# Weighted one-hots on ScalarE, batched addresses and early place loads in a graph-network kernel

## What was changed

Three edits are made together.

In `adjacency`, `weighted` moves from DVE to ACT. Instead of comparing again in float32, ACT multiplies the bf16 target one-hots by the edge's weight (four activations with function Copy and a per-partition scale). The new semaphore `s_weighted` counts them. PE's `products` waits for it, ACT's `load` waits for it in place of `s_hot`, and `s_hot` is now raised by the last `destinations` instruction. DVE's own wait on `s_sums` ahead of `weighted` goes with the step.

In `first_places` and `other_places` the test on the kind of group number is dropped, so that the 24 groups written out have their addresses worked out ahead as well. This holds for the gate pass and for the attention passes.

In `add_groups` the 25 numbers are loaded in batches of four (seven batches) behind the scans 2, 8, 14, 20, 26, 32 and 38, without the bounds check at run time, and the 25 copies follow each other.

```diff
@@ adjacency
+        s_weighted = room.sem("s_weighted")
...
                 def load(n, b, first):
                     if not first:
-                        act.wait_ge(s_hot, n - 3)
+                        act.wait_ge(s_weighted, n - 3)
...
+                def weighted(n, b, first):
+                    act.wait_ge(s_hot, n + 1)
+                    for j in range(G):
+                        last = nc.scalar.activation(hd_weighted[:, b % 2, j], hd[:, b, j], ACT.Copy,
+                                                    scale=rec[:, b, j, W - CW:W - CW + 1])
+                    last.then_inc(s_weighted, 1)
...
-                in_turns(act, [(load, 0), (widen, 2), (store_turned, 3)], SLOTS)
+                in_turns(act, [(load, 0), (widen, 2), (weighted, 2), (store_turned, 3)], SLOTS)
...
                 def products(n, b, first):
                     pe.wait_ge(s_wide, n + 1)
+                    pe.wait_ge(s_weighted, n + 1)
...
                 def destinations(n, b, first):
                     for j in range(G):
-                        v.tensor_scalar(hd[:, b, j], mem["iota_bf"][:], column(b, j, DL), None, ALU.is_equal)
-
-                def weighted(n, b, first):
-                    if past(n, 2):
-                        dve.wait_ge(s_sums, n - 1)
-                    for j in range(G):
-                        last = v.tensor_scalar(hd_weighted[:, b % 2, j], mem["iota"][:], column(b, j, DL),
-                                               column(b, j, W), ALU.is_equal, ALU.mult)
+                        last = v.tensor_scalar(hd[:, b, j], mem["iota_bf"][:], column(b, j, DL), None, ALU.is_equal)
                     last.then_inc(s_hot, 1)
...
-                in_turns(dve, [(sources, 0), (add_up(0), 2), (destinations, 0), (add_up(1), 2), (weighted, 0),
-                               (add_up(2), 2), (add_up(3), 2)], SLOTS)
+                in_turns(dve, [(sources, 0), (add_up(0), 2), (destinations, 0), (add_up(1), 2), (add_up(2), 2), (add_up(3), 2)], SLOTS)
@@ first_places, other_places
-    if not isinstance(n, int):
-        for j in range(2):
-            for base in mem["table_d_at"]:
-                pe.to_reg(at[j] * 2 + base)
+    for j in range(2):
+        for base in mem["table_d_at"]:
+            pe.to_reg(at[j] * 2 + base)
...
-    if not isinstance(n, int):
-        for j in range(2, G):
-            for base in mem["table_d_at"]:
-                pe.to_reg(at[j] * 2 + base)
-        for base in mem["table_s_at"]:
-            pe.to_reg(s * 2 + base)
+    for j in range(2, G):
+        for base in mem["table_d_at"]:
+            pe.to_reg(at[j] * 2 + base)
+    for base in mem["table_s_at"]:
+        pe.to_reg(s * 2 + base)
@@ add_groups
     for w in range(SW):
         ch.note(v.tensor_tensor_scan(parts[:, w], carry, parts[:, w], 0.0, ALU.mult, ALU.add))
+        if w % 6 == 2 and len(last) < NB:
+            c = len(last)
+            _, at = nc.values_load_multi_w_load_instructions(
+                mem["last"][0:1, c:min(c + G, NB)], engines=[dve.engine], min_val=0, max_val=NG - 1,
+                skip_runtime_bounds_check_because="tile_tables counts the groups of a block")
+            last += list(at)
     dve.wait_ge(ch.sem, ch.base + ch.n)
     for c in range(NB):
-        at = nc.vector.value_load(mem["last"][0:1, c:c + 1], min_val=0, max_val=NG - 1)
-        ch.note(v.tensor_copy(mem["sums"][:, c], parts[:, :, bass.ds(at, 1)].rearrange("p w o -> p (w o)")))
+        ch.note(v.tensor_copy(mem["sums"][:, c], parts[:, :, bass.ds(last[c], 1)].rearrange("p w o -> p (w o)")))
```

More of the change, by code:

```diff
@@ L1171, in load_places, with first_places, other_places @@
     return values
-def first_places(pe, mem, n, values):
+def first_places(pe, mem, values):
     first = pe.snap(values[0] >> 11)
     at = [v.with_bounds(min_val=0, max_val=(NB - 1) * DW) for v in (first, *values[1:])]
-    if not isinstance(n, int):
-        for j in range(2):
-            for base in mem["table_d_at"]:
-                pe.to_reg(at[j] * 2 + base)
+    for j in range(2):
+        for base in mem["table_d_at"]:
+            pe.to_reg(at[j] * 2 + base)
     return at
-def other_places(pe, mem, n, values, at):
+def other_places(pe, mem, values, at):
     s = pe.snap(values[0] - at[0] * FIRST).with_bounds(min_val=0, max_val=(NB - 1) * SW3)
-    if not isinstance(n, int):
-        for j in range(2, G):
-            for base in mem["table_d_at"]:
-                pe.to_reg(at[j] * 2 + base)
-        for base in mem["table_s_at"]:
-            pe.to_reg(s * 2 + base)
+    for j in range(2, G):
[3 more added lines that the diff above has]
+        pe.to_reg(s * 2 + base)
     return at + [s]
-def places(nc, pe, mem, n):
-    values = load_places(nc, mem, n)
-    return other_places(pe, mem, n, values, first_places(pe, mem, n, values))
 def spots(nc, mem, n):
@@ L1307, in addresses @@
                 def addresses(n, b, lap):
-                    at[b] = other_places(pe, mem, n, at[b], first_places(pe, mem, n, at[b]))
+                    at[b] = other_places(pe, mem, at[b], first_places(pe, mem, at[b]))
                 def gathers(n, b, lap):
@@ L1534, in first_addresses @@
                         pe.to_reg((n - 3) * 2 + tops_at)
-                    at[b] = at[b], first_places(pe, mem, n, at[b])
+                    at[b] = at[b], first_places(pe, mem, at[b])
                 def other_addresses(n, b, lap):
-                    at[b] = other_places(pe, mem, n, *at[b])
+                    at[b] = other_places(pe, mem, *at[b])
                 def gathers(n, b, lap):
@@ L1695, in add_groups @@
     v = nc.vector
+    last = []
     for w in range(SW):
         ch.note(v.tensor_tensor_scan(parts[:, w], carry, parts[:, w], 0.0, ALU.mult, ALU.add))
+        if w % 6 == 2 and len(last) < NB:
[4 more added lines that the diff above has]
+            last += list(at)
     dve.wait_ge(ch.sem, ch.base + ch.n)
     for c in range(NB):
-        at = nc.vector.value_load(mem["last"][0:1, c:c + 1], min_val=0, max_val=NG - 1)
-        ch.note(v.tensor_copy(mem["sums"][:, c], parts[:, :, bass.ds(at, 1)].rearrange("p w o -> p (w o)")))
+        ch.note(v.tensor_copy(mem["sums"][:, c], parts[:, :, bass.ds(last[c], 1)].rearrange("p w o -> p (w o)")))
     dve.wait_ge(ch.sem, ch.base + ch.n)
```

## What the kernel has to compute

```python
# first stack: a gate pass, then 4 attention layers
msg = gate * h[dst] * (cw * mj)[:, None]
agg = segment_sum(msg, src, num_segments=N)
tot = clip(segment_sum(mj, src, num_segments=N), 1e-08, None)
...
for i in range(4):
    Q = ln(h @ Wq[i]); K = ln(h @ Wk[i])
    score = (Q[src] * K[dst]).sum(-1) + 0.1 * (edge_attr * Q[src][:, :40]).sum(-1) + logm[dst]
    es = exp(minimum(score - segment_max(score, src)[src], 20.0))
    denom = segment_sum(es, src, num_segments=N)
    aggi = segment_sum((es / denom[src])[:, None] * (h[dst] @ Wm[i]), src, num_segments=N)
    ...
# second and third stack: repeated propagation over the same edges
m = segment_sum(w[:, None] * h[row], col, num_segments=n)               # 5 steps
agg = segment_sum(f[src] * edge_weight[:, None], dst, num_segments=n)   # 10 steps
# fourth stack: a relation-typed message pass
agg = segment_sum(h2[src, rel_type] * norm, dst, num_segments=N)
```

## The kernel as it stood

| | |
|---|---|
| median of three runs | 10,812.19 us |
| profiled execution, time | 10,808.11 us |
| profiled execution, span from first to last instruction | 10,806.3 us |
| PE busy / PEld busy | 7996.5 us / 6358.4 us |
| DVE busy / ACT busy / POOL busy | 6360.1 us / 3284.2 us / 4654.0 us |
| mean granted TensorE clock | 0.836 of full speed |
| adjacency, first to last `add_up` | 1610.9 to 3162.9 us |
| gate pass, first to last gather | 3244.2 to 3872.1 us |
| four attention passes, first to last gather | 4018.0 to 7748.8 us, with tables and updates between them |

### Its profile

The page is one execution under the profiler, slowest core; times in us unless marked ns, Lnnn a source line. Parts: engine busy times, 40 slices in busy tenths (PEclk is TensorE's granted clock), DMA queues, the critical chain, the costliest instruction groups (busy, mean ns, idle before and its releaser), DMA issues. The chain is left out here.

```text
span 10806.3 us, 328339 instructions
## 1 busy us (share of the span) xinstructions
PE 7996.5 (74%) x107650; PEld 6358.4 (59%) x107651; DVE 6360.1 (59%) x21371; ACT 3284.2 (30%) x11512; POOL 4654.0 (43%) x6218
## 2 busy tenths in 40 slices
PE   2999967777758849976995799499668788853323
PEld 1777745555547738965995699389634344443333
DVE  6444459999976768895886788688820100011112
ACT  3222213333323316652663466166400000000000
POOL 0777750000005624531552355045347566436665
PEclk9999997667668979987997999699879899855555
DMA  7222227777759948963993799189669899611112
GB/s 309 59 59 60 59 56 223 221 223 221 223 166 292 310 124 228 248 174 100 247 248 87 187 247 246 42 233 247 160 245 338 309 365 361 234 29 18 18 18 18
DMA packets 2230027, 1960.08 MB, mean 181 GB/s; under 512 B 1473446, under 2 KB 1872326, under 8 KB 2191078
## 3 DMA queue, kind: packets, MB, share of 16 engines
q1 hardware_dynamic: 1872642, 1712.86, 52.7%
q10 hardware_dynamic: 252000, 173.83, 5.2%
q0 software_dynamic: 105216, 71.18, 3.8%
HBM read 1481.79 MB, written 473.73 MB: 181 GB/s over the span
## 5 line engine op out<-in xcount | busy, mean ns | idle before, releaser
L1615 POOL TENSOR_TENSOR s_rest<-s_msg 128x196 f32<-128x196 f32 x1488 | 762.5, 512 | 2236.7 <-ACT s_msg L1597 1831.0
L1214 PE MATMUL s_gotd<-m_table_d,s_hot 128*128 x17856 | 1423.4, 205 | 202.7 <-DMA s_hot<-OHT 193.6
L1597 ACT ACTIVATE s_msg<-s_gotd,s_es 128x49 f32<-128x49 f32 x5952 | 1304.2, 302 | 48.7 <-ACT s_es L1590 0.5
L1214 PE MATMUL s_small<-m_table_s,s_hot 128*128 x17856 | 1300.9, 185 | 1.2 <-issue 1.1
L1214 PEld LDWEIGHTS s_gotd<-m_table_d,s_hot 128*128 128x128 bf16 x17856 | 1030.5, 96 | 401.6 <-issue 235.3
L1871 POOL DMA_INDIRECT REC<-m_sums x800 | 951.3, 1189 | 356.5 <-issue 349.1
L456 POOL DMA_INDIRECT REC<-rec,place x800 | 943.3, 1179 | 328.8 <-issue 214.9
L2134 POOL DMA_INDIRECT l_row<-H,l_rec x816 | 782.7, 959 | 615.3 <-DMA l_rec<-REC 320.2
L1904 PE MATMUL p_acc<-p_row,p_feats 128*64 128x512 f32 (+1 forms) x4032 | 901.4, 570 | 162.7 <-DMA p_row<-ADJ 160.7
L1648 DVE TENSOR_REDUCE s_tops<-s_mt 128x512 f32 (+1 forms) x1488 | 1014.7, 682 | 2.8 <-PE s_mt L1558 2.5
L1214 PEld LDWEIGHTS s_small<-m_table_s,s_hot 128*128 128x128 bf16 x17856 | 1002.3, 97 | 14.3 <-issue 2.2
(11 more groups left out here) (418 smaller groups left out, 19673.3 us busy)
## 6 DMA issues: line engine op xcount, KB each, us to landing
s_hot<-OHT SPq DMA_DIRECT2D x1488, 384.0 KB
p_row<-ADJ SPq DMA_DIRECT2D x288, 1600.0 KB
ADJ<-a_acc SPq DMA_DIRECT2D x1488, 128.0 KB
s_rec<-REC SPq DMA_DIRECT2D x1488, 98.0 KB
OHT<-a_turned ACTq DMA_DIRECT2D x372, 384.0 KB
g_hot<-OHT SPq DMA_DIRECT2D x372, 384.0 KB
REC<-fill SPq DMA_DIRECT2D x124, 624.0 KB, 10.1
g_rec<-REC SPq DMA_DIRECT2D x372, 108.0 KB
```

Of the source, the lines that this page charges most:

```text
L1214: last = nc.tensor.matmul(out, hot, table[k][:, bass.ds(at, w)], start=(k == 0), stop=(k == 2))
L1597: last = nc.scalar.activation(msg[:, b % KEPT, j], gotd[b % KEPT][:, j, SW:2 * SW], ACT.Copy, scale=es[:, b % 2, j:j + 1])
L1615: nc.gpsimd.tensor_tensor(rest[:, b % KEPT].rearrange("p g w -> p (g w)"), msg[:, b % KEPT].rearrange("p g w -> p (g w)"), upper(msg[:, b ...
```

## Expected

DVE was taken to bound adjacency, with slow first groups and load-bound copies in the passes. From the profiled 10,808.1 us, -26 - 108 - 72 gave 10,602, stated as 10,605 us after the median's offset; range 10,540 to 10,690.

## Timing with the edit

The edit saved 1.5% of the run time.

| | before | after |
|---|---|---|
| median of eight runs each, same chip | 10,813.08 us | 10,646.72 us (10,636.77 to 10,653.89) |
| ratio, 95% interval | | 0.9845 [0.9835, 0.9856] |
| span of the profiled execution | 10,806.3 us | 10,629.4 us |
| adjacency, first to last `add_up` | 1552.0 us | 1570.3 us |
| gate pass, first to last gather group | 627.3 us | 612.3 us |

The kernel is 1.55% faster, 166 us at the median. Adjacency lost 18.3, the gate pass gained 15, the attention passes 102, and the ends of the passes 79. The forecast had -26, -12, -96 and -72. So two of the three parts came out a little better than forecast, and the first has the wrong sign.

The account below looks back on a forecast made before the run.

Parts of the forecast that it names:

- Part 1: Adjacency: moving the weighted one-hots from DVE to ACT gains 26 us, bounds 56 better and 4 worse.
- first step: Adjacency: the one-hots' move shortens the stage by 20 to 30 us; a longer stage makes this wrong.
- What bounds the kernel: DVE sets adjacency's pace at 4.19 us a group; passes start slower than their loop, and their final copies await loads.
- Once it is filled, ACT sets the pace: Adjacency: after ACT's room is used up, its serial list sets the pace and DVE's further gain is lost.
- Room on ACT is 1.19 us a group: Adjacency: ACT's 1.29 us wait less 0.10 for starting the next instruction is free for new work.
- I take 1.12: Adjacency: the four activations add 1.12 us a group on ACT, the middle of 1.04 and 1.20.
- The rival without overlap: Adjacency: the four activations take 1.63 us on ACT, ACT's turn 4.63, the kernel 10,796 us; chance 0.08.
- New waits at nothing: Adjacency: the new waits of PE, DVE and ACT cost nothing, since ACT's list hides them.
- Part 2: First 24 groups of the passes: addresses ahead gain 108 us (96 attention, 12 gate), bounds 74 to 144.
- new code is slower than repeated code: First 24 groups of the passes stay slow, addresses ahead gain 0 to 60 us, kernel 10,684; chance 0.13 with its alternative.
- Part 3: Ends of the five passes: batched place loads gain 14.5 us each, 72 in all, bounds 56 to 79.

Follow-up runs that it names:

- longer_body: Changed kernel with 12 groups instead of 4 in adjacency's loop body on all four engine lists: 10,597.28 us, ratio 0.981.
- imm_scale: Changed kernel with a constant 0.5 as scale of the four activations, the multiplication by the edge's weight left out: 10,492.39 us, ratio 0.971.
- two_and_two: Changed kernel with two of the four weighted one-hots on ACT and two on DVE, with a semaphore of their own: 10,429.88 us, ratio 0.965.
- one_more_turn: Changed kernel with 36 instead of 24 groups written out in PE's list of the attention passes: 10,659.25 us, ratio 0.9856.
- load_on_pool: Changed kernel with adjacency's load of the edge numbers issued by POOL, not ACT: 10,539.68 us, ratio 0.9753.

## Looking back

### Why the prediction was right, and where it was not

The total was forecast at 10,605 us and came to 10,647, inside the range. In the spans -206 was forecast and -177 came. Part 1 missed by 44 us and has the wrong sign: its +18 lies outside the bounds of -56 to +4, and a stage longer than before is what the prediction itself named as the sign that its first step is wrong. Parts 2 and 3, whose mechanisms held, gave 16 us back. So the total is inside the range by the two large parts and by the width of the range, not because every step held.

| term | forecast | by the spans | alone, by the ratio |
|---|---|---|---|
| part 1, one-hots to ACT | -26 (-56 to +4) | +18 | +24 [+14, +34] |
| part 2, addresses | -108 (-144 to -74) | -117 | -109 [-125, -93] |
| part 3, place loads | -72 (-79 to -56) | -79 | -81 [-95, -66] |

**What bounds the kernel: right.** DVE set adjacency's pace, and freed of four instructions it stands idle.

**"Once it is filled, ACT sets the pace": right, and it is the step on which the rest hangs.** ACT's list was seen to be serial, and it is.

**"Room on ACT is 1.19 us a group": the step that failed.** It was read from one inner turn (2204.92 to 2209.03, 4.11 us) and then used against the mean of 4.19. Of four turns of the kernel before, three are 4.11 and the fourth, with DVE's loop end, is 4.42; so the mean of 4.19 holds 0.075 of DVE's loop end. ACT has a loop end too, which was hidden in its idle time. Once its list is full, it costs 0.6 us in every fourth turn, 0.15 a group. The difference, (0.15 - 0.075) x 372 = 28 us, is missing in the forecast. `longer_body` takes two thirds of the loop ends away and gets 33 us back.

**"I take 1.12" for four activations: too small.** They took 1.18 us, 0.06 x 372 = 22 us, inside the bounds of 1.04 and 1.20: the SBUF row was the nearer one, not both equally. The rest of an inner turn, 4.08 - 1.18 = 2.90, was 4.11 - 1.19 = 2.92 in the forecast, which gives 7 us back: 28 + 22 - 7 = 43 of the 44 us. By the figures of the Trainium skill, "ScalarE: Activation LUTs", section "What ACT_TABLE_LOAD costs", the four take an estimated 1.17, and the trace agrees to 0.01; the gain of 7 us worked out from it missed all the same, as it stood on the same room. `imm_scale` puts the pointer operand at 92 ns of the 388, where that section has 93.

**The rival without overlap.** The four overlap, so it is out. But the sign it gave the part was the right one, for another reason: an engine with 1.19 us of room was given 1.18 and the end of its own loop. In `two_and_two` DVE's two instructions take 97.9 us over 164 groups, 0.60 a group, and ACT's two 113.4, 0.69: nearly one price, and neither engine has room for all four. That the Trainium skill, "ScalarE: Activation LUTs", section "Rules for kernel authors", sends multiplications to VectorE therefore decides little here; the length of the two lists does.

**New waits at nothing: right.** ACT's inner turn equals its list, and nothing in it waits for `s_hot` or `s_sums`.

**Part 2: right.** 51.6 to 54.2 us for the first 24 groups of the attention passes where 54.6 was taken, 46.0 in the gate pass where 50 was. The rival "new code is slower than repeated code" is half true: `one_more_turn`, where twelve new groups later in the pass take 2.22 to 2.34 us each, makes it the likely reason why these groups stop at 2.15 to 2.26 us and not at the loop's 1.99, and the forecast had taken its 2.15 between the two paces of the earlier trace rows. The 483.5 us of idle time on issue in the earlier trace rows were no support for this part: they are mostly weight loads' idle time, 214 us of it ahead of the passes, and the rest did not fall. The gate pass gained 16 us there, not 12, as the first groups now draw 324 GB/s, above the 310 taken as the limit.

**Part 3: right, a little small.** The copies are 0.12 apart, the lower of the two values named, not the 0.17 that was taken; and the step from the last scan to the first copy fell to 1.04 us, where it had been 1.7 to 2.0, as it no longer holds a load. Together 15.5 to 16.2 us a pass.

### What to carry to other kernels

When work moves to an engine with idle time, add up that engine's whole list for a full round of its loop, with the issue of transfers and the end of the loop, and compare it with the mean turn; one inner turn shows too much room. If it comes out near the turn, share the work instead of moving it. A change of several parts is best timed part by part: here one of three was a loss, and the total hid it.

### What the runs showed of the hardware that was not expected

- SP's load of four store places takes 0.30 us in the kernel before and in `two_and_two`, but 0.72 in the changed kernel (both 2000 to 2600 us; min, median, max in ns). In the changed kernel most of its loads begin while ACT widens or runs its activations, but most of those of the kernel before begin while ACT widens too, and take 0.30 all the same. With four activations on ACT it is slower in every run (0.44 in `imm_scale`, 0.48 in `load_on_pool`, 0.65 in `longer_body`, at the median). What makes it slower, no run isolates. It brought SP's own list to 3.99 us in an inner turn (2205.41 to 2209.39), 0.09 from ACT's.

```profile
L732 SPq TENSOR_LOAD <-m_entry x141: 428/722/863, 2002.2 to 2596.4; - x141
```

```profile
L733 SPq TENSOR_LOAD <-m_entry x163: 294/297/303, 2002.3 to 2597.8; - x163
```

- A loop body of 12 groups on DVE, 14 working instructions each, cost 3.7 us a round, with packets on an instruction queue; with 12 instructions each (`longer_body`) there were no instruction packets.
- DVE's queue ran loads of registers while eleven scans still stood ahead of the engine.
